# A decoder on eight cores: work lists of the state-space stage reordered, loads split, and a four-step convolution moved to channels on partitions

### Which function is being tuned?

```
x = layernorm(x + mamba2(x))        # bitlinear in, causal conv of 4 taps, silu, SSD scan, gate, bitlinear out
x = layernorm(x + latent_attention(x, ctx))
x = layernorm(x + lut_ffn(x))       # weights are lut[index], silu(gate) * up
x = layernorm(x + s4d(x))           # below
x = layernorm(x + grouped_attention(x, ctx))
x = layernorm(x + fp8_ffn(x))

def s4d(x):                          # the axis of length T = x.shape[0] = 4 is the sequence
    k = kernel(...)                  # (256 channels, 4 taps)
    return causal_conv(x, k) + x * D_param

def weight_quant(w):                 # of both bitlinears: -1, 0 or 1
    scale = max(mean(abs(w)), 1e-5)  # over the whole matrix
    return clip(round(w / scale), -1, 1)
```

### What does the change do?

Loads: the norm weight, the identity with the causal mask, and the two halves of the input weights are loads of their own; the small constants and the second half of the tokens come behind them. The output weights' absolute sum, their scale and their signs come later. In the state-space stage the order of all lists is changed, the third set of convolution diagonals (never multiplied) is dropped, and the sign passes are issued one at a time. In `s4d` the tokens are transposed once, so that channels stand on partitions and a tap is a scalar of each partition; VectorE does the taps, and the result is transposed back. The diff, cut to its core:

```diff
-LOADS = [["early"], ["x0"], ["x1"], ["consts"], ["w_in"], ["w_out"], ...
+LOADS = [["norm"], ["x0"], ["ident"], ["w_in0"], ["w_in1"], ["early"], ["consts"], ["x1"], ["w_out"], ...
-        SILU = tuple((h, c) for h in range(2) for c in SILU_ORDER[h])
+        SILU = ((0, 4), (1, 4)) + tuple((h, c) for h in range(2) for c in SILU_ORDER[h] if c != CX)
@@ TensorE @@
-            pe.wait_ge(done["cdiag"], 1)
-            convolve(0, 4)
-            weight_sum(1)
...
                 last.then_inc(mm["wql"], 1)
+            convolve(0, 4)
             quantised_in(1)
...
+            conv_channels(1, CHUNKS[1][:1])
             convolve(0, 2)
+            conv_channels(1, CHUNKS[1][1:2])
...
-            conv_channels(1, CHUNKS[1][:2])
             masked_decays()
             weights(1)
+            decays()
             convolve(1, 4)
-            decays()
+            conv_channels(1, CHUNKS[1][2:])
             convolve(1, 2)
-            conv_channels(1, CHUNKS[1][2:])
+            weight_sum(1)
...
             keys_by_queries(0)
+            keys_by_queries(1)
             convolved(0)
-            keys_by_queries(1)
-            weights(3)
+            weights(1)
...
             states_out(0)
+            weights(1)
             convolved(1)
             states_out(1)
...
-            weights(4)
+            weights(1)
             values_out((0, 1))
...
+            weights(4)
             pe.wait_ge(done["y_q"], 1)
...
-            weights(3)
+            weights(2)
             x_transposed(1, x_a, 0, 1)
...
-            s4_coefficients(0)
-            s4_coefficients(1)
             probs_transposed("p0T", "p0", 1)
...
             keys(0, (0, 1))
+            pe.wait_ge(ln_x, 3)
+            k = claim("s4_in", (done["s4m"], KD))
+            for c in range(KD):
+                last = tr(ps[:, k, c * P:(c + 1) * P], x_a[:, c * P:(c + 1) * P], ident)
+            last.then_inc(mm["s4"], 1)
             keys(1, (0, 1))
             k = claim("s4", (ln_x, 4))
-            for l in range(B):
-                pe.wait_ge(done["s4m"], l + 1)
-                first = CONST["shift"][0] + Q * (B - 1 - l)
-                last = mmul(ps[:, k, 0:D], consts[:, first:first + P], s4m[:, l, :], start=(l == 0), stop=(l == B - 1))
+            for c in range(KD):
+                pe.wait_ge(done["s4m"], c + 1)
+                last = tr(ps[:, k, c * P:(c + 1) * P], s4y[:, c, :], ident)
@@ ScalarE @@
             sums_of_squares(0)
+            rstd(0)
+            for k in range(KD):
+                act.wait_ge(load["w_in%d" % k], loaded["w_in%d" % k])
+                last = fn(le_in[:, k, :], w_in[:, k, :], ACT.Abs, accum_out=wst[:, 2 * k:2 * k + 1])
+            last.then_inc(done["wabs"], 1)
+            quantised_out(0)
+            sums_of_squares(1)
...
-            for n, c in enumerate(DIAGS):
-                for q in range(TAPS):
-                    last = fn(cdiag[:, n, q, :], ident, ACT.Identity, scale=par("conv_w")[:, TAPS * c + q:TAPS * c + q + 1])
-            last.then_inc(done["cdiag"], 1)
-            rstd(0)
-            act.wait_ge(load["w_in"], loaded["w_in"])
-            fn(le_in[:, :, :].rearrange("p k n -> p (k n)"), w_in[:, :, :].rearrange("p k n -> p (k n)"), ACT.Abs,
-               accum_out=wst[:, 0:1]).then_inc(done["wabs"], 1)
-            quantised_out(0)
-            sums_of_squares(1)
-            act.wait_ge(load["w_out"], loaded["w_out"])
-            fn(le_out[:, :, :].rearrange("p k n -> p (k n)"), w_out[:, :, :].rearrange("p k n -> p (k n)"), ACT.Abs,
-               accum_out=wst[:, 1:2]).then_inc(done["wabs"], 1)
...
+            act.wait_ge(load["w_out"], loaded["w_out"])
+            fn(le_out[:, :, :].rearrange("p k n -> p (k n)"), w_out[:, :, :].rearrange("p k n -> p (k n)"), ACT.Abs,
+               accum_out=wst[:, 1:2]).then_inc(done["wabs"], 1)
             signs(1)
-            evacuated(2)
             act.wait_ge(done["sp_floor"], 1)
             fn(row[:, 0, :], rowt[:, 2, :], ACT.Ln).then_inc(done["ln_dt"], 1)
-            signs(2)
+            evacuated(2)
+            sign_pair(le_in[:, :, 0:DI], w_inq[:, :, 0:DI], w_in[:, :, 0:DI], 0)
...
-            convolved(0, SILU_ORDER[0])
+            convolved(0, SILU_ORDER[0][:1])
             act.wait_ge(done["convC"], 1)
             fn(cvc[:, :, :], cvt[:, :, :], ACT.Silu).then_inc(done["siluC"], 1)
+            convolved(1, SILU_ORDER[1][:1])
+            convolved(0, SILU_ORDER[0][1:])
...
+            xT_out(4)
             key_norm(0)
-            xT_out(4)
+            keys_out(1)
             key_norm(1)
@@ VectorE @@
-            convolve(0, range(1, 2))
-            scaled_in(1, CHUNKS[1][:1])
+            convolve(0, range(1, 2), (first,))
...
+            scaled_in(1, CHUNKS[1][:1])
...
-            planes(4)
+            planes(5)
             dve.wait_ge(mm["y"], 1)
...
+            dve.wait_ge(done["w_signs"], 2)
+            tt(w_outq[:, :, :], w_outq[:, :, :], le_out[:, :, :], ALU.add).then_inc(done["woutq"], 1)
-            planes(3)
+            planes(2)
...
-            for l in range(B):
-                dve.wait_ge(done["kk"], l // 2 + 1)
-                tt(s4m[:, l, :], x_a[:, :], kk4[:, l, :], ALU.mult).then_inc(done["s4m"], 1)
-
+            dve.wait_ge(done["s4_taps"], 1)
             dve.wait_ge(mm["s4"], 1)
+            src = ps[:, bank["s4_in"], 0:KD * P].rearrange("p (c t) -> p c t", c=KD)
+            summed = [chain(ts(s4y[:, c, :], src[:, c, :], s4k[:, c, 0:1], ALU.mult)) for c in range(KD)]
+            for l in range(1, B):
+                for c in range(KD):
+                    after(summed[c])
+                    ins = v.scalar_tensor_tensor(s4y[:, c, l * Q:], src[:, c, 0:(B - l) * Q], s4k[:, c, l:l + 1], s4y[:, c, l * Q:], ALU.mult, ALU.add)
...
```

More of the change, by code:

```diff
@@ L112 @@
 CONST, CONST_W = columns([
[L113 to L118, removed]
+    ("qcs", Q), ("kcos", SK), ("ksin", SK), ("kidx", SK), ("hsel", NH), ("decay", 3), ("eye", 32), ("kq", PLANES), ("kb", PLANES),
+    ("sgn", PLANES), ("ident", P), ("causal", Q)])
+FRONT = CONST["ident"][0]
+LOADS = [["norm"], ["x0"], ["ident"], ["w_in0"], ["w_in1"], ["early"], ["consts"], ["x1"], ["w_out"],
+         ["ctxT", "w_kvc", "w_kr2", "seg", "w_dq"], ["xo", "decay_rows"], ["w_uqT", "w_ukT"],
+         ["w_qr2"], ["params", "w_uvT", "w_o", "w_f"], ["w_k", "w_v", "w_q"], ["w_o2"]]
 class BankRing:
@@ L259, in decoder @@
         le_out = at(A_WX + KD * DIN + KI * D + KD * DIN // 2, [KI, D], BF16, end=A_GX)
-        xtok = at(A_WX, [NK, DI])
+        xtok = [at(A_WX + i * DI, [DI]) for i in range(5)] + [at(A_WX + KD * DIN + KI * D + i * DI, [DI]) for i in range(2)] + [at(A_SW, [DI])]
         ql = at(A_WX, [B, H // 2, Q])
@@ L401, in tiles @@
             return range(4 * h, 4 * h + 4)
-        where = {"early": params[:, 0:EARLY], "params": params[:, EARLY:], "consts": consts, "ctxT": ctxT, "w_kvc": w_kvc, "w_kr2": w_kr2, "w_dq": w_dq, "seg": seg,
-                 "w_in": w_in, "w_out": w_out, "w_uqT": w_uqT, "w_ukT": w_ukT, "w_qr2": w_qr2, "w_uvT": w_uvT, "w_o": w_o,
+        where = {"norm": params[:, 0:D], "early": params[:, D:EARLY], "params": params[:, EARLY:], "ident": consts[:, FRONT:], "consts": consts[:, 0:FRONT], "ctxT": ctxT, "w_kvc": w_kvc, "w_kr2": w_kr2, "w_dq": w_dq, "seg": seg,
+                 "w_in0": w_in[:, 0, :], "w_in1": w_in[:, 1, :], "w_out": w_out, "w_uqT": w_uqT, "w_ukT": w_ukT, "w_qr2": w_qr2, "w_uvT": w_uvT, "w_o": w_o,
                  "w_k": w_k, "w_v": w_v, "w_q": w_q, "w_o2": w_o2, "w_f": w_f, "decay_rows": decay_rows,
@@ L409, in get @@
             queue.dma_start(where[name], dram[name]).then_inc(load[name], 16)
-        for name in ("consts", "ctxT", "w_kvc", "w_kr2", "w_dq", "seg", "w_uvT", "w_o", "w_o2", "w_f", "decay_rows"):
+        for name in ("ctxT", "w_kvc", "w_kr2", "w_dq", "seg", "w_uvT", "w_o", "w_o2", "w_f", "decay_rows"):
             where[name] = where[name][:]
@@ L461, in weight_sum @@
                 k = claim(("wsum", j), (done["wscale"], j + 1))
-                mmul(ps[:, k, 0:1], ones[:, :], wst[:, j:j + 1], start=True, stop=True).then_inc(mm["wsum"], 1)
+                parts = ((0, 2), (1,))[j]
+                for i in parts:
+                    last = mmul(ps[:, k, 0:1], ones[:, :], wst[:, i:i + 1], start=(i == parts[0]), stop=(i == parts[-1]))
+                last.then_inc(mm["wsum"], 1)
             made = []
@@ L548, in _ @@
                    lambda q: qT[:, q, 0:NK * P].rearrange("p (b t) -> p b t", b=B)[:, :, S - HALO:S], KD).then_inc(mm["C"], 1)
+            conv_channels(1, CHUNKS[1][:1])
             convolve(0, 2)
+            conv_channels(1, CHUNKS[1][1:2])
             def convolved(h):
-                pe.wait_ge(done["silu"], CC * (h + 1))
+                pe.wait_ge(done["silu"], max(silu_at(h, c) for c in range(KI)))
                 for i in range(4 * h, 4 * h + 4):
@@ L971, in _, with diagonals @@
```

(74 more changed lines are left out.)

88 lines of the change are left out of this document (44 added, 44 removed).

### What did one profiled run look like?

The page is one execution under the profiler, slowest core; times in us unless marked ns, Lnnn a source line. Parts: engine busy times, 40 slices in busy tenths (PEclk is TensorE's granted clock), DMA queues, the critical chain, the costliest instruction groups (busy, mean ns, idle before and its releaser), DMA issues.

```text
span 183.9 us, 3690 instructions; the slowest of 8 cores (180.1 to 183.9 us)
## 1 busy us (share of the span) xinstructions
PE 151.8 (83%) x1448; PEld 108.2 (59%) x1448; DVE 117.1 (64%) x259; ACT 88.8 (48%) x193; POOL 50.9 (28%) x136
## 2 busy tenths in 40 slices
PE   0084799999769999769999999999999999899320
PEld 0084268644266896327887456786869995578100
DVE  0488999679699469886397562987432277400563
ACT  2497676877997483322121651542384311533101
POOL 3002881398892000048877010000004000000000
PEclk9999699999985899988999999999999996999975
DMA  5999996699980003999960650000000000000000
GB/s 142 232 285 339 247 158 105 131 305 273 161 133 2 4 4 68 318 306 220 167 127 5 214 242 4 0 4 0 0 5 0 0 4 0 0 0 0 0 0 30
DMA packets 5249, 19.46 MB, mean 106 GB/s; under 512 B 720, under 2 KB 1552, under 8 KB 4624
## 3 DMA queue, kind: packets, MB, share of 16 engines
q1 hardware_dynamic: 3504, 14.84, 26.9%
q0 software_dynamic: 1728, 4.39, 15.4%
HBM read 23.49 MB, written 0.13 MB: 128 GB/s over the span
## 4 chain that ended last, share of the span: by engine, by line
PE 46%; DVE 7%; ACT 3%; issue 1%; DVEq 0%
PE ps L427 14%; PE ps L489 9%; PE ps L855 4%; PE ps L836 2%; PE ps L694 2%; PE ps L719 2%; PE ps L825 2%; ACT arena L911 2%; PE ps L793 2%; PE ps L847 2%; ACT lnrs L911 1%; DVE lnst L1263 1%; PE ps L700 1%; PE ps L678 1%; PE ps L757 1%
## 5 line engine op out<-in xcount | busy, mean ns | idle before, releaser
L914 ACT ACTIVATE arena<-ps 128x512 f32<-128x512 f32 (+3 forms) x33 | 15.3, 521 | 15.0 <-PE ps L700 5.4
L911 ACT ACTIVATE arena<-arena 128x512 f32<-128x512 f32 (+3 forms) x24 | 14.8, 640 | 11.4 <-DVE arena L1257 6.8
L1260 DVE TENSOR_SCALAR arena<-rep,consts 128x1536 bf16<-128x1536 bf16 (+2 forms) x22 | 13.8, 650 | 4.6 <-PE ps L489 4.5
L489 PE MATMUL ps<-arena,dmat 128*32 128x384 bf16 (+2 forms) x264 | 15.2, 351 | 1.8 <-DVE arena L1260 1.8
L1693 POOL DMA_DIRECT2D rep<-in_idx x12 | 7.2, 608 | 31.3 <-DVE arena L1260 23.8
L454 PE MATMUL ps<-arena,cdiag 128*128 128x512 f32 x32 | 14.7, 601 | 0.0
L500 PE MATMUL ps<-identb 128*128 128x128 bf16 x70 | 5.9, 259 | 9.7 <-POOL causalb L1687 9.7
L1409 DVE SCALAR_TENSOR_TENSOR arena<-arena,params 128x512 f32<-128x512 f32 x18 | 12.7, 767 | 0.0
L427 PE MATMUL ps<-arena 128*128 128x512 bf16 (+2 forms) x38 | 10.5, 427 | 2.0 <-DVE arena L1339 2.0
L1677 POOL TENSOR_TENSOR arena<-arena 128x512 f32<-128x512 f32 (+1 forms) x3 | 2.8, 932 | 32.0 <-ACT arena L911 32.0
L500 PEld LDWEIGHTS ps<-identb 128*128 128x128 bf16 x70 | 5.5, 119 | 9.8 <-issue 9.7
(11 more groups left out here) (277 smaller groups left out, 361.6 us busy)
## 6 DMA issues: line engine op xcount, KB each, us to landing
w_o<-in_w_o SPq DMA_DIRECT2D x2, 2048.0 KB, 10.7
arena<-in_w_q SPq DMA_DIRECT2D x1, 2048.0 KB, 15.0
rep<-in_idx POOLq DMA_DIRECT2D x4, 384.0 KB, 11.6
rep<-in_idx POOLq DMA_DIRECT2D x4, 345.0 KB, 10.3
rep<-in_idx POOLq DMA_DIRECT2D x4, 343.0 KB, 11.9
arena<-in_w_in SPq DMA_DIRECT2D x1, 1288.0 KB, 11.2
arena<-in_x SPq DMA_DIRECT2D x2, 512.0 KB, 8.9
U<-in_w_uqT SPq DMA_DIRECT2D x1, 768.0 KB, 12.8
```

Of the source, the lines that this page charges most:

```text
L489: last = mmul(ps[32 * g:32 * g + 32, bank[("w", c)], 0:w], dmat[:, 1 if signs else 0, m, p, :], plane[:, g, :], start=(m == 0 and p == 0), ...
L911: return nc.scalar.activation(out_, in_, func, **kw_)
L914: return nc.scalar.activation(out_, in_, ACT.Copy)
L1260: return v.tensor_scalar(o, a, s1, s2, op0, op1)
```

### How long did it take before?

| | before |
|---|---|
| median of runs | 185.0 us |
| the profiled execution | 185.75 us |
| its span on the slowest core | 183.9 us (the cores: 180.1 to 183.9 us) |
| TensorE matmuls busy | 151.8 us, 83% |
| VectorE busy | 117.1 us, 64% |
| ScalarE busy | 88.8 us, 48% |
| GpSimd busy | 50.9 us, 28% |
| mean granted TensorE clock, that core | 0.934 |
| chain that ended last: TensorE, VectorE, ScalarE | 46%, 7%, 3% of the span |

### Faster or slower?

Change in run time: -4.4%.

The changed kernel takes 178.77 us, the median of four runs (176.84 to 180.09), against 185.08 us (184.84 to 186.1) for the kernel before on the same chip. The ratio is 0.9559, 95% interval 0.9488 to 0.9629, so the change saves 4.4% (3.7 to 5.1%). Some executions of either kernel run with the cores of one die at a lower granted clock and some per cent longer; they are left out of the ratio and of all later times, here two of the four, which leaves 176.84 and 178.14 us, median 177.5. The profile is of the run of 178.14 us.

A forecast was written before the change was run, and what follows sets the result against it. It took the chain of waits to run through TensorE almost without a gap from the first layer norm on. Terms 3.3 + 1.0 + 0.3 - 0.5 = 4.1 us took 185.0 to 180.9 us, range 178.6 to 183.9 us (8 in 10).

The forecast's parts named there:

- Quantised weights and first channel product 1.0 us sooner: Start of the kernel: absolute sum starts on a first half of input weights; first channel product, at 19.62 us, 1.0 us sooner.
- The two waits of 1.43 and 1.27 us gone: TensorE's waits for query silu and last first-half silu mostly go: 2.7 us, with 0.4 us allowed for new waits.
- The taps' broadcast worth 1.0 of its 1.91 us: Second convolution's tap broadcast on TensorE disappears; second transpose of probabilities then meets its softmax early, so 1.0 us counted.
- The second convolution itself: nothing, and 0.3 us for the key norm: New transposes and VectorE operations cost about the old products and matmuls; key norm moved from ahead of transposed copy, 0.3 us.
- One table-lookup step deferred, 0.5 us: One step moves from the recurrence to the stretch of 115 matmuls in 4.99 us, costing about 0.5 us there.
- The way to the other side, a longer list of ScalarE that makes TensorE wait 5 us: Recurrence: absolute sum and sign pass ahead of the decays' logarithm eat all gains, ending at 186 us; slower by over 0.2%: 0.09.

### Why was the prediction wrong in size?

The forecast was 180.9 us, a gain of 4.1 us; the measured gain is 7.6 us (185.08 to 177.5 us; ratio 0.9559, 0.9488 to 0.9629). The direction was right. The sum had no term for TensorE's clock, it counted the gain in waits 0.85 us too high, and it counted the second convolution's part about 1 us too low. The range, 178.6 to 183.9 us, was too narrow on the fast side for want of the first.

The main cause of the measured outcome is in the state-space stage, from the transposes of the second half's quantised tokens to those of the recurrence's output, which went from 43.4 to 38.4 us. On the slowest core TensorE's idle time in it fell by 1.45 us (3.36 to 1.91 us), and the same matmuls took 3.35 us less (39.84 to 36.49 us), because the granted clock no longer fell to 1.2 GHz behind two waits. In the kernel before it fell in that stretch on all eight cores of the trace, for 3.4 to 10.2 us, and in the changed kernel on none. With the two waits of the kernel before merely filled by matmuls that nobody reads, the same stage took 41.2 us on the five cores where the fall then stayed away: 2.2 us come from the clock alone, and the other 2.8 us need the new order of the lists as well, since in the old one TensorE then waits 0.8 us for a sign pass of ScalarE. The second cause is the new form of the second convolution, about 2.3 us (with its old form put back in the changed kernel, the down product came 2.0 us later behind the same start and the query squares 0.3 us more).

Point by point:

- *Quantised weights and first channel product 1.0 us sooner.* The medians say 1.05 us. But the prediction carried this gain through to the recurrence's output, and in the trace it is gone at once: the list had been changed to need the absorbed key weights earlier, TensorE waits for their load until 24.25 us (2.49 us on the slowest core), and the second quantised transposes start at 31.0 us, against 30.85 us before. One trace decides little here: in two variants of the changed kernel whose lists are the same up to this point (key silus late, second convolution old) the median start was 29.3 and 29.7 us, and in the three with the old lists and filled waits 30.0 to 30.7 us.
- *The two waits of 1.43 and 1.27 us gone.* They are. But new waits of 0.28, 0.61 and 0.43 us came, for a plane, for the decays and ahead of the second half's transposes, 1.3 us where the prediction allowed 0.4, so the idle time fell by 1.45 us and not by 2.3. The reason named for the second wait was wrong too: those transposes waited for a PSUM bank that the second half's key silu had to read out first, not for the last silu of the first half.
- *The missing term: the clock.* The sum priced each wait at its own length. The step that failed is "2.7 us. With both, and 0.4 us allowed for new waits, the recurrence's output comes 1.0 + 2.7 - 0.4 = 3.3 us earlier": matmuls behind the waits ran at half speed, which cost another 3.35 us in this stage. Two later falls of the kernel before are gone too: one worth 1.5 us on seven cores (51.2 us without it, 52.7 us with it, from the output's transposes to the down product) and one worth 1.7 us on five (27.8 against 29.5 us, from the query squares to the last head product). The first of these followed a wait of 1.77 us, which is 1.11 us in the changed kernel, and it is absent on all 32 cores in the traces of the changed kernel and its three variants. The other followed no wait, and came back on two cores with the key silus late and on five with the old second convolution, so its absence in one trace may be chance. Which of the lists' changes removed them was not isolated.
- *The taps' broadcast worth 1.0 of its 1.91 us.* Too low. With the old form put back, 2.0 us came back on TensorE's list: 1.8 us of broadcast, and 0.64 us of waiting for GpSimd that only the earlier list has, less 0.43 us. The discount assumed that the second transposes of probabilities would wait for their softmax; they do, but these 0.43 us only. The broadcast's own price is therefore 1.4 us.
- *The second convolution itself: nothing, and 0.3 us for the key norm.* The stage from the down product to the query squares takes 14.5 us before and 14.6 us after; with the old form in the changed kernel 14.9 us. Right within 0.3 us.
- *One table-lookup step deferred, 0.5 us.* The closing stretch went from 4.99 us for 115 recorded matmuls to 5.48 us for 132. The price is right. But the step did not come out of the recurrence, whose stage has eight steps in both kernels; it came from the stretch behind it.
- *The way to the other side, a longer list of ScalarE that makes TensorE wait 5 us.* It came at 0.6 us, as the wait for the decays, which the kernel before does not have. With the output weights' absolute sum, scale and sign passes early again, that wait was 1.7 us on all eight cores, and the clock fell on it on four.

The Trainium skill, "TensorE: Matmul & The Clock Gate", section "Part 1: The HAM clock gate", says that the throttled state is the default and that activity releases it, and its section "HAM oscillation" describes a kernel that falls back to the lower clock each time it waits for data. The traces here agree in kind for the falls behind waits: full clock down to 0.50 behind waits of 1.43 and 1.27 us, of 1.77 us, and of 1.71 us; but the wait of 1.04 us was followed by a fall on two of eight cores only. Waiting is not all of it: the fall at 152.9 us came with TensorE busy in every microsecond from 140 us on.

What stays open: the clock's share of the time, as distinct from its share of the stage. An estimate: over 15 executions of the kernel before, a core's span shrinks by 1.1 us for each 0.01 of its mean granted clock, and that mean rose from 0.942 to 0.960, which makes 2.0 us of the 7.5 us between the mean spans (181.0 and 173.5 us). Cores that were granted at least 0.965 took 177.2 us before (11 of them) and 173.3 us after (7), which leaves 3.6 us to the clock. So it has between a quarter and a half of the gain, and the lists and the second convolution the rest. The kernel with the waits filled to size ran in 179.96 us in its one run, a larger gain than the stage's 2.2 us, and the one with the overlong filler gained nothing (0.9992). Nor was the new order of the decays, the split of the loads or the spreading of the table-lookup steps tried alone.

### What carries over to other kernels?

When a list of TensorE shows short waits, read the granted clock of the microseconds behind them before pricing them: if it halves, the wait costs its own length and half of the stretch that follows, as far as TensorE sets the pace there. Filling the wait with matmuls that nobody reads tests this cheaply, but size the filler by the trace: 2.78 us of filler in a gap of 1.27 us hid the effect in the time. It makes falls rarer and does not end them: in three traces with filled waits the first fall stayed on 5 of 24 cores, against all eight without. And a gain at the front of a list is only kept if the next load lands earlier too; look for the next operand that comes from outside.

### What did the runs show of the hardware?

- The granted clock fell behind the two waits of 1.43 and 1.27 us (the second 0.67 us on two cores) on all eight cores of the trace, for 3.4, 6.8 or 10.2 us; behind one wait of 1.04 us on two of eight cores, for 3.4 us; and, with the two waits filled, on three of eight cores behind waits of 0.65 and 0.21 us.
- It also fell without a wait: at 152.9 us in the kernel before, with TensorE busy in every microsecond from 140 us on, and in the same place on four other cores.
- The same kernel shows falls on different cores and in different places from one execution to the next, and different cores differ within one: in the kernel before, the mean granted clock of single cores ran from 0.912 to 0.953 within one execution, with spans of 180.1 to 183.9 us. A stage's time is therefore to be read on several cores, those with the fall and those without it apart.
- An f32 matmul of 52 columns took about as long in this filler as two records of 0.12 us (24 records of 12 instructions in 2.78 us), 0.23 us for each, where a bf16 one of 128 columns took 0.07 us (14 in 0.94 us).
